# A graph network's node passes on one core: elu ahead of the masks in DVE's order, and the output bias moved from GpSimd's last pass to DVE's middle pass

### What is the reference?

```python
# layer 0: message passing with batch norm, gives h0; then
x1 = layernorm(x + h0)
# layer 1: attention (4 heads of 32) over the edges and a loop from each node to itself
h   = elu(x1 @ w_in + b_in)
x_l, x_r = h @ w_l + b_l, h @ w_r + b_r
a   = softmax over the edges into a node of  sum(leaky_relu(x_l[src] + x_r[dst] + e) * att)
agg = segment_sum(x_l[src] * a, dst)
h2  = elu(agg + bias_conv)
out = layernorm(x1 + h2 @ w_out + b_out)
```

### What does the change do?

Three things. In the last pass DVE's list puts `elu` right behind `join`, ahead of `relative`, `choose` and `own_share`. In the last pass GpSimd no longer adds the output bias: its stage `with_bias` and the tiles `xb` are gone, DVE's `residual` reads the loaded x1 rows, and those rows' load waits for `r` and has a lag of 3. In the middle pass DVE has a new stage, `with_output_bias` with lag 3 between `linear` and `residual`, which adds the output bias to x1 into a new tile `x1b`; the scratch table gets `x1b` and GpSimd's `normalise` waits for that stage where it waited for the store.

```diff
+            x1b = [sb(f"x1b{u}", [P, TILES, D], F32, ctx) for u in range(2)]
...
                 def store_x1(i, u):
                     g = i * 2 + u
-                    need(sp, x1_sb, g + 1, gate)
-                    sp.dma_start(group_rows(x1_t, g, D), x1[u][:, :, :]).then_inc(st_x1[u], 16)
+                    need(sp, x1b_sb, g + 1, gate)
+                    sp.dma_start(group_rows(x1_t, g, D), x1b[u][:, :, :]).then_inc(st_x1[u], 16)
...
                 def normalise(i, u):
                     g = i * 2 + u
                     need(pool, nrm, g + 1, gate)
-                    need(pool, st_x1[u], i * 16, gate)
+                    need(pool, x1b_sb, g - 1, gate)
                     need(pool, x1t_ps, g - 1, gate)
...
+                def with_output_bias(i, u):
+                    g = i * 2 + u
+                    dve.wait_ge(x1_sb, g + 1)
+                    need(dve, st_x1[u], i * 16)
+                    nc.vector.tensor_tensor(x1b[u][:, :, :], x1[u][:, :, :], bout[:, :].unsqueeze(1).broadcast_to([P, TILES, D]), ALU.add
+                                            ).then_inc(x1b_sb, 1)
...
-                run_stages(dve, [(leak, 6), (linear, 4), (residual, 1), (elu, 4), (stat[0], 1), (stat[1], 1), (stat[2], 1),
+                run_stages(dve, [(leak, 6), (linear, 4), (with_output_bias, 3), (residual, 1), (elu, 4), (stat[0], 1), (stat[1], 1), (stat[2], 1),
                                  (stat[3], 1), (aggregate, 1)], GROUPS)
...
                 def load_x1(n, b):
                     g = n * RING + b
-                    need(sp, xb_sb, g - (RING - 1), gate)
+                    need(sp, r_sb, g - (RING - 1), gate)
...
-                run_ring(sp, [(load_x1, 2), (store, 9), (load_xl, 1), (load_rows, 0)], GROUPS)
+                run_ring(sp, [(load_x1, 3), (store, 9), (load_xl, 1), (load_rows, 0)], GROUPS)
...
-                def with_bias(n, b):
-                    g, u = n * RING + b, b % 2
-                    need(pool, x1_in[b], (n + 1) * 16, gate)
-                    need(pool, r_sb, g - 1, gate)
-                    nc.gpsimd.tensor_tensor(xb[u][:, :, :], x1[b][:, :, :], bout[:, :].unsqueeze(1).broadcast_to([P, TILES, D]), ALU.add
-                                            ).then_inc(xb_sb, 1)
...
-                run_ring(pool, [(mean, 4), (with_bias, 2), (scales, 4), (weigh_self, 1)], GROUPS)
+                run_ring(pool, [(mean, 4), (scales, 4), (weigh_self, 1)], GROUPS)
...
                 def residual(n, b):
                     g, u = n * RING + b, b % 2
                     dve.wait_ge(o_ps, g + 1)
-                    dve.wait_ge(xb_sb, g + 1)
+                    dve.wait_ge(x1_in[b], (n + 1) * 16)
                     need(dve, o_sb, g - 1)
                     need(dve, mean_sb, g - 1)
                     for k in range(TILES):
-                        last = nc.vector.scalar_tensor_tensor(r[u][:, k, :], ps_o[:, k * D:(k + 1) * D], 1.0, xb[u][:, k, :], ALU.mult, ALU.add,
+                        last = nc.vector.scalar_tensor_tensor(r[u][:, k, :], ps_o[:, k * D:(k + 1) * D], 1.0, x1[b][:, k, :], ALU.mult, ALU.add,
                                                               accum_out=total[u][:, k:k + 1])
...
-                run_ring(dve, [(join, 2), (relative, 0), (choose, 0), (own_share, 1), (elu, 3), (payload, 0), (residual, 3)], GROUPS)
+                run_ring(dve, [(join, 2), (elu, 3), (relative, 0), (choose, 0), (own_share, 1), (payload, 0), (residual, 3)], GROUPS)
```

More of the change, by code:

```diff
@@ L921, in build @@
                 ("ex_sb", "lin_sb", "el_sb", "l_ps", "r_ps", "z_ps", "z_sb", "s_ps", "l_sb", "r2_sb", "s_sb"))
-            zb_sb, stat_sb, mv_sb, dstep = sem("n2_zb"), sem("n2_stat"), sem("n2_mv"), sem("n2_step")
+            zb_sb, stat_sb, mv_sb, dstep, x1b_sb = sem("n2_zb"), sem("n2_stat"), sem("n2_mv"), sem("n2_step"), sem("n2_x1b")
             scope.pop()
             spent = [*h_in, *x_in, *st_x1, *st_l, *st_r, yt, y_ps, r_sb, nrm, x1_sb, x1t_ps, x1t_sb, h_ps, ex_sb, lin_sb, el_sb, l_ps, r_ps,
-                     z_ps, z_sb, s_ps, l_sb, r2_sb, s_sb, zb_sb, stat_sb, mv_sb, dstep]
+                     z_ps, z_sb, s_ps, l_sb, r2_sb, s_sb, zb_sb, stat_sb, mv_sb, dstep, x1b_sb]
             block = ctx.enter_context(nc.Block())
@@ L1371, in build @@
             coef = [sb(f"coef{u}", [P, TILES, HEADS], F32, ctx) for u in range(2)]
-            xls, agg, xb, r, o = ([sb(f"{name}3{u}", [P, TILES, D], F32, ctx) for u in range(2)] for name in ("xls", "agg", "xb", "r", "o"))
+            xls, agg, r, o = ([sb(f"{name}3{u}", [P, TILES, D], F32, ctx) for u in range(2)] for name in ("xls", "agg", "r", "o"))
             ex, lin, el = ([sb(f"{name}3{u}", [P, G], F32, ctx) for u in range(2)] for name in ("ex", "lin", "el"))
@@ L1382, in build @@
                 ("w_ps", "mc", "rel", "pick", "pay", "n_ps", "coef", "xls", "agg", "g_ps", "ex", "el", "o_ps"))
-            xb_sb, r_sb, mean_sb, ssq_sb, step, nrm, o_sb, zero = (sem("n3_" + s) for s in
-                ("xb", "r", "mean", "ssq", "step", "nrm", "o", "zero"))
+            r_sb, mean_sb, ssq_sb, step, nrm, o_sb, zero = (sem("n3_" + s) for s in
+                ("r", "mean", "ssq", "step", "nrm", "o", "zero"))
             block = ctx.enter_context(nc.Block())
```

### What did one profiled run look like?

One profiled execution on the slowest core, in us unless ns is written; L12 is line 12 of the kernel. 1 busy time (PEld: TensorE's weight loads), 2 busy tenths in 40 slices (PEclk: granted clock), 3 DMA queues, 4 the chain that ended last, 5 costly groups with the idle time before them and its releaser, 6 DMA issues. The chain is left out here.

```text
span 2822.1 us, 66938 instructions
## 1 busy us (share of the span) xinstructions
PE 2343.7 (83%) x16497; PEld 1895.8 (67%) x16497; DVE 1724.7 (61%) x5268; ACT 1195.8 (42%) x2943; POOL 1680.0 (60%) x2314
## 2 busy tenths in 40 slices
PE   0899999987999889999998888888815777777776
PEld 0676666665777668777776776767605777777775
DVE  6445445445888866666665444444466777777775
ACT  0112212213555457777775111111103666666666
POOL 2666666660111177777775777777704666666665
PEclk9999999998999989999999999999957889999998
DMA  2666766666888667777776777777705555555552
GB/s 80 169 172 172 176 170 175 174 161 191 266 266 267 205 206 242 244 242 245 243 244 192 209 215 207 211 216 209 206 18 177 165 166 169 165 165 167 168 165 98
DMA packets 613698, 535.99 MB, mean 190 GB/s; under 512 B 46388, under 2 KB 491649, under 8 KB 613628
## 3 DMA queue, kind: packets, MB, share of 16 engines
q1 hardware_dynamic: 578524, 457.09, 54.2%
q0 software_dynamic: 33472, 78.11, 10.9%
q10 hardware_dynamic: 1632, 0.07, 0.0%
HBM read 343.24 MB, written 191.85 MB: 190 GB/s over the span
## 5 line engine op out<-in xcount | busy, mean ns | idle before, releaser
L666 POOL DMA_INDIRECT xe<-in_x,srcc x392 | 369.9, 944 | 217.9 <-issue 99.2
L1156 POOL DMA_INDIRECT gl<-xl,srct x392 | 380.2, 970 | 137.0 <-issue 104.3
L1478 PE MATMUL ps_n<-pay,pick 128*128 128x132 f32 x2156 | 305.4, 304 | 2.0 <-DVE pay L1559 1.2
L1478 PEld LDWEIGHTS ps_n<-pay,pick 128*128 128x128 f32 x2156 | 286.1, 213 | 4.5 <-issue 1.5
L744 ACT ACTIVATE mT<-ps_m,cols 128x512 f32<-128x512 f32 x98 | 67.3, 687 | 450.0 <-PE ps_m L721 450.0
L711 PE MATMUL ps_x<-pick,xw 128*128 128x180 f32 (+5 forms) x1176 | 220.5, 339 | 40.9 <-issue 35.4
L1495 PE MATMUL ps_o<-wout,el 128*128 128x128 f32 x784 | 126.3, 310 | 150.9 <-DVE el L1580 150.9
L711 PEld LDWEIGHTS ps_x<-pick,xw 128*128 128x128 f32 x1176 | 194.0, 193 | 77.0 <-issue 56.3
L962 POOL TENSOR_SCALAR x<-r,ty 128x128 f32<-128x128 f32 x392 | 215.2, 560 | 43.2 <-POOL ty L195 42.4
L807 POOL DMA_DIRECT2D h_t<-hT x98 | 54.1, 552 | 294.5 <-DVE hT L873 291.6
L1217 DVE TENSOR_SCALAR picka<-posba,lane 128x180 f32<-128x180 f16 (+4 forms) x490 | 140.7, 353 | 143.1 <-DMA posba<-positions 143.1
(11 more groups left out here) (282 smaller groups left out, 5800.1 us busy)
## 6 DMA issues: line engine op xcount, KB each, us to landing
xn<-in_x_tiles SPq DMA_DIRECT2D x196, 256.0 KB, 3.1
xwa<-xr SPq DMA_DIRECT2D x98, 330.0 KB
rw<-rows SPq DMA_DIRECT2D x98, 322.5 KB, 3.7
xw<-in_x SPq DMA_DIRECT2D x98, 320.0 KB, 3.5
rwn<-rows SPq DMA_DIRECT2D x98, 320.0 KB, 3.2
xr<-xro SPq DMA_DIRECT2D x98, 264.0 KB, 3.5
rows<-mu SPq DMA_DIRECT2D x98, 258.0 KB
h_t<-hT POOLq DMA_DIRECT2D x98, 256.0 KB, 3.0
```

Of the source, the lines that this page charges most:

```text
L666: pool.indirect_dma_start(out=xe[u][:, k, :], out_offset=None, in_=x, in_offset=bass.IndirectOffsetOnAxis(ap=srcc[:, t:t + 1], axis=0)).th ...
L1156: pool.indirect_dma_start(out=gl[b][:, k, :], out_offset=None, in_=xl_t, in_offset=bass.IndirectOffsetOnAxis(ap=srct[:, t:t + 1], axis=0)) ...
L1478: last = nc.tensor.matmul(ps_n[u][:, t // 2, (t % 2) * ROWR:(t % 2 + 1) * ROWR], pick[u][:, at:at + P], pay[u][:, w, :], start=first, stop ...
```

### How long did it take before?

| | before |
|---|---|
| median of 3 runs | 2826.91 us (2824.87 to 2828.87) |
| profiled execution, its own time | 2823.76 us |
| its span in the profile | 2822.1 us |
| PE busy | 2343.7 us, 83% |
| DVE busy | 1724.7 us, 61% |
| ACT busy | 1195.8 us, 42% |
| POOL (GpSimd) busy | 1680.0 us, 60% |
| middle pass, 1250 to 1400 us: busy PE, DVE, ACT, POOL | 150.0, 104.8, 106.1, 113.7 of 150 us |
| last pass, 2200 to 2760 us: busy PE, DVE, ACT, POOL | 435.3, 411.3, 372.2, 369.4 of 560 us |
| granted TensorE clock in those two stretches | 1.00 and 0.90 |

### What was expected?

The prediction took a loop of waits across engines to bound the last pass, GpSimd's loop next, and TensorE the middle pass. 2827 us less 70 in the last pass plus 8 in the middle gave 2765 us, range 2718 to 2808.

### What happened to the run time?

The edit saved 5.1% of the run time.

| | before | after |
|---|---|---|
| median | 2826.59 us (2824.87 to 2828.87, 4 runs) | 2682.78 us (2679.66 to 2685.52, 4 runs) |
| ratio | | 0.949 (0.9474 to 0.9507) |
| span of the profiled execution | 2822.1 us | 2682.0 us |
| mean granted TensorE clock of the span | 0.940 | 0.961 |
| first and last `x1T` matmul of the middle pass | 1003.4, 1529.1 us | 1003.4, 1529.7 us |

The kernel got 143.8 us faster, more than twice the 62 us of the forecast, and outside its range. All of it lies in the last pass: from its first to its last normalisation it took 653.9 us before and 512.5 after, 141.4 less.

A forecast was written before the change was run, and what follows sets the result against it.

The forecast's parts named there:

- the 62 us of the forecast: Whole kernel: 70 us gained in the last pass, 8 us lost in the middle pass, 2827 to 2765 us.
- a loop of waits sets the last pass: Last pass: waits across engines set the 6.83 us step; TensorE stands 2.08 us for elu, behind 1.28 us of masks.
- the gain is limited by GpSimd: Last pass: the full 2 us will not come back, since GpSimd closes in next, its own loop about 5.81 us.
- The size of that limit: Last pass: GpSimd's loop about 5.81 us, 6.1 us a group expected, a gain of 0.72 us, 70 us over 98 groups.
- the sum of the forecast: Whole kernel: 2827 - 70 (last pass) + 8 (middle pass) = 2765 us.
- taking the bias add off GpSimd gives little: Last pass: the 1.27 us add lay inside ScalarE's squares time, GpSimd still waiting 76.1 us behind it; loop shortened little.
- The middle pass at 8 us for the new add: Middle pass: DVE's add of about 0.68 us fits its 1.45 us exp wait but delays norm terms, 0.08 us a group.
- The rival, the delayed residual: Middle pass: GpSimd on the path for 0.68 us, 67 us; last pass gains only 49 us: 2845 us; slower 0.08.

### Why was the prediction wrong?

The main cause of the outcome is the order of DVE's list. With elu moved ahead of the masks and nothing else changed, the kernel took 2705.08 us against 2827.99, 122.9 us of the 143.8. It acts twice. The step at full clock got shorter, in the last pass from 6.36 to 5.53 us, (6.36 - 5.53) * 98 = 81 us: elu no longer stood behind a subtraction and 1.28 us of masks, and TensorE's wait for it fell from 1.52 to 0.53 us a step. And TensorE kept its clock: before, 18 of 81 steps held matmuls at 1.2 GHz and took 8.46 us, 0.47 us a step or 46 us over 98 groups; with the order changed there were none. That this second part is the clock, and that it comes from TensorE's stops, is shown apart: the old order with eight unused matmuls put into each stop ran at full clock and took 2784.64 us, 43.4 us less. The two parts make 127 us, near the 122.9 measured.

Point by point:

- That a loop of waits sets the last pass, with the masks ahead of elu on it: right. TensorE's wait for elu, 1.52 us a step before, is 0.30 in the changed kernel.
- That the gain is limited by GpSimd, whose loop closes in next: right in kind. In the changed kernel GpSimd no longer waits for DVE, only for ScalarE's squares, and its chain sums to 5.34 us of a step of 5.31.
- The size of that limit is the step that failed. The prediction took GpSimd's loop as the mean step less GpSimd's waits for DVE, 5.81 us, put 0.3 us on it for no row, and so forecast 6.1 us a group, a gain it took as 0.72 us (6.83 - 6.1 is 0.73). The step fell by 1.52 us, to 5.31. The waits were also read a little wrong: of the 84 us taken as waits for r and coef, those two name 60.9 + 13.6 + 2.7 = 77.2, 0.94 us each, which makes the loop 5.89. But no loop of 5.8 or 5.9 us stood there, because durations were taken as fixed that depended on what DVE ran beside them. From before to after, GpSimd's power of 128x4 fell from 1448 to 1074 ns on average, the stretch in which it adds the bias and waits for the squares from 2.22 to 1.99 us, its shift from 297 to 201 ns, its `tmp` from 236 to 193. With 0.03 us at the product `xls`, that is 0.77 us; 0.25 us of idle time ahead of `xls` stayed, which the prediction had counted as gone. An operation that is blocked by another engine shows as busy, so "the mean step less the waits" was too long a floor.
- The clock was in no term of the sum of the forecast, though the granted clock of this stretch was read as 0.90. It did not make the floor too long: in the kernel before, in the steps over 8 us, GpSimd waited about 2.8 us for DVE, and in the others about 0.5; what was left was 5.8 and 5.9 us, so its waits took up what TensorE lost. What was missed is that 0.47 us of the 6.83 would come back with the stops.
- That taking the bias add off GpSimd gives little because it lay inside the wait for the squares: right that it is little, and right that the squares' stretch hardly changes (2.02 us with the new order and the add, 1.99 without the add). Alone, in the old order, it gave 20.4 us (2807.61 against 2827.99); on top of the new order it gave 22.3 (2705.08 to 2682.78). There GpSimd waits for no DVE result with or without the add, and its own three small operations got shorter by 0.25 us together (`tmp` 287 to 193 ns, power 1201 to 1074, shift 229 to 201) while the step fell by 0.22, from 5.53 to 5.31. Beside the add, elu took 1339 ns and not 684. So contention accounts for this gain, as the rows have it; no run separates it further.
- The middle pass at 8 us for the new add: right in kind, and smaller. DVE's wait for exp fell from 68.2 to 35.8 us in the stretch read and took the add's 32.7 us whole; the pass got 0.6 us longer. The rival, the delayed residual putting GpSimd on the path for 67 us, did not come.

GpSimd's power in the kernel before, last pass:

```profile
L1453 POOL TENSOR_TENSOR scale<-tmp,expo 128x4 f32<-128x4 f32 x82 | 118.7, 1448 | 15.0 <-POOL tmp L1451 15.0
```

The mean hides two cases: between 2200 and 2760 us power took 1.04 to 1.09 us in the 53 cases in which DVE was not in elu when it started, and 2.14 us on average in the 29 in which it was (behind elu DVE goes straight on to the payload product, rows times coefficients for the message sums, which held power as well). In the changed kernel that second case did not occur between 2200 and 2640 us.

How the contention shows in the kernel before, last pass:

```profile
2510.26 1.28 POOL L1438 TENSOR_TENSOR xb<-x1n,bout 128x512 f32<-128x512 f32 x1
...
2510.88 0.68 DVE L1543 TENSOR_TENSOR rel<-mc,node 128x5 f32<-128x5 f32 x1 [0.67 <-ACT pay L1508]
```

The bias add ends at 2511.54 and the subtraction of 128x5, which takes 0.16 us alone, at 2511.56: it was held until the add was done. And in two neighbouring steps, power first and elu first:

```profile
2506.56 1.08 POOL L1453 TENSOR_TENSOR scale<-tmp,expo 128x4 f32<-128x4 f32 x1 [0.18 <-POOL tmp L1451]
...
2506.75 0.68 DVE L1580 SCALAR_TENSOR_TENSOR el<-ex,lin 128x512 f32<-128x512 f32 x1
...
2512.87 0.68 DVE L1580 SCALAR_TENSOR_TENSOR el<-ex,lin 128x512 f32<-128x512 f32 x1
2512.93 2.26 POOL L1453 TENSOR_TENSOR scale<-tmp,expo 128x4 f32<-128x4 f32 x1 [0.18 <-POOL tmp L1451]
```

The Trainium skill, "SBUF — State Buffer", section "Who interferes with whom", states that a DVE instruction with two SBUF inputs contends with a GpSimd instruction that reads SBUF, and that the order of issue decides which of the two blocks. The traces agree with this where the first of the two is an operation on 128x512 or the payload product: 0.68 us for 0.16 here with GpSimd's add first, and with DVE's elu first GpSimd's `tmp` took 1.42 us and not 0.19 (bias moved, old order). A short GpSimd operation that came first did not hold DVE: all 38 elus of before that started inside a power took 0.68 or 0.69 us.

On the clock, the granted clock was 0.89 with TensorE stopped 1.5 us a step on average, and 1.00 with those stops cut to 0.53 us or less, or filled. The Trainium skill, "TensorE: Matmul & The Clock Gate", section "What's actually happening", says that the gate is set by how busy TensorE has been of late; the run with the unused matmuls agrees, 43.4 us faster with more work.

Two more durations have their cause in the traces. The squares' stretch got shorter because ScalarE began them sooner: 0.26 us behind the end of GpSimd's `negmean` on average before, where it was often still at the copies of the columns, and 0.05 us in the changed kernel. And before, shift took 0.40 or 0.41 us in the 38 cases in which it started inside DVE's payload product, and 0.20 in the other 43.

What stays open: how the 81 us of the new order at full clock divide between elu's earlier place for TensorE and GpSimd's power, which no longer starts inside elu (1448 ns before, 1201 with the order alone). No run separates them. And that the loop of GpSimd and ScalarE is all that holds the changed kernel's step is argued, from its parts (5.34 of 5.31 us) and from the chain of the work that ended last in its profile, on which TensorE has 0% of the span where it had 9%.

### What carries over to other kernels?

In a staged loop, put the operation that another engine waits for ahead of those that are due only a step later; here that one line was worth 122.9 us. Before summing a step, split the steps by granted clock: where the stretch's clock is under 1, a change that takes TensorE's stops away can give that back as well (0.47 us a step here). And a floor built from another engine's busy time is too high where short operations show long means: compare the mean with the shortest (power 1448 against 1036 ns), and reckon a second floor from the shortest, as the neighbour in time may move.

### What did the runs show of the hardware?

- In the kernel before, 18 of 81 steps held matmuls at 1.2 GHz. TensorE had stood still before each projection, 1.52 us on average and never over 2.2 us. Unused matmuls in the stops made the kernel 43.4 us faster, with a granted clock of 1.00 where it was 0.89.
- A GpSimd operation on 128x4 of 0.19 us took 1.42 us (1058 ns on average) when it started just behind a DVE operation with two SBUF inputs, followed by another.
- Taking the GpSimd add away moved the blocking rather than ending it: from the subtraction (623 to 160 ns) to `tmp` (232 to 1058 ns) in the old order. With the order changed and the add kept, elu took it (684 to 1339 ns). Only with both parts changed were all four, subtraction, elu, `tmp` and power, short (159, 684, 193 and 1074 ns).
- GpSimd's power on 128x4 took 1.04 to 1.09 us or, started inside DVE's elu, 2.14 on average; an elu started inside a power took its usual 0.68 us.
